# Spreading the routing weights of two expert slots with two half-height matmuls, and the expert stages' loops written out

## The chip, the cores and the metric

The kernel runs on one NeuronCore of one Trainium2 chip. The metric is the device time of one execution in microseconds, the median of several runs. A profile of one further execution is at hand; its line numbers are those of the kernel's source.

## The reference

Four stages follow one another on 4096 tokens of width 128, each ending in a residual and a layer norm. Stage 0 is a decaying linear attention with 16 heads of 8, stage 2 a causal linear attention with 16 heads of 64. Stages 1 and 3 are mixtures of experts with a shared expert, and the change lies there:

```
# stage 1: 32 experts, 8 chosen;  stage 3: 16 experts, 4 chosen;  inner width 64
hg  = einsum('nh,eih->nei', x, Wg)
hu  = einsum('nh,eih->nei', x, Wu)
act = silu(hg) * hu
y   = einsum('nei,ne,ehi->nh', act, cw, Wd)     # cw: routing weight of each token and expert
y   = y + silu(x @ Ws_g.T) * (x @ Ws_u.T) @ Ws_d.T
```

All experts are computed for all tokens; cw is zero where an expert was not chosen.

## The kernel before

The tokens are cut into 8 groups of 512 (`NG`, `GROUP`), held transposed: width on partitions, tokens along the free axis. In an expert stage a *slot* is a pair of experts, whose two inner widths of 64 fill the 128 partitions: 16 slots in stage 1 and 8 in stage 3 (`NPAIR`), and one more slot for the shared expert. Each fp32 product is made of three fp32r matmuls of 512 columns (`product`, L682 to L684: high by high, high by rest, rest by high).

For a slot TensorE does four steps (`main13`, L773 to L809): *gate* (three matmuls into bank 0 or 1), *up* (three, into bank 2 or 3), *weight* (L806, one matmul into bank 4 or 5) and *down* (three into bank 6, of the slot three places earlier, `LAG`). The weight step copies each expert's routing weight onto the 64 partitions of its inner width. Its moving operand is `CW`, which has for each token three bf16 parts of the 32 routing weights on 96 partitions; its stationary operand is `sel`, a 96 by 128 matrix of ones and zeros per slot. So the matmul is bf16, 96 rows high and 512 columns long. It waits until the bank is free, that is, until VectorE has weighed the slot two places earlier (`f_h`).

ScalarE takes the silu of gate (L1125), VectorE multiplies it by up (L1342) and then the slot before by its spread weights (`weigh`, L1317), ScalarE rounds the result (L1038) and GpSimd takes the rest (L1582), which *down* reads. Each engine's instructions stand in one hand-written order (`schedule`). The layer norm and, from stages 0 and 2, the routing of the next expert stage are cut into steps (`tail`) that are hooked into the units of the next group. So the first group of an expert stage carries the routing of the last groups of the stage before, on VectorE (`route`, L1445 to L1526), and the splitting of the expert weights.

`schedule` (L340 to L358) writes groups 0, 1, 6 and 7 of stages 1 and 3 out, and runs groups 2 to 5 in a loop of two rounds with two groups each; in the loop, waits compare with a register. Stage 2 is written out whole. `sel` is loaded once by one DMA (L623) and rounded by ScalarE in stage 0 (L1100); the parts of the routing weights are made by VectorE (L1521 to L1525), transposed by TensorE (L1007) and copied into `CW` by ScalarE (L1220).

Of the kernel before, what the change touches and what calls it, by code (L numbers as in the profile page):

```python
# [22 lines left out]
F32 = mybir.dt.float32  # L23
F32R = mybir.dt.float32r
BF16 = mybir.dt.bfloat16
# [143 lines left out]
def units_ffn(i):  # L169

    return [(s, k, 0) for k in range(NPAIR[i] + 1) for s in ("gate", "up", "weight", "down")]


# [133 lines left out]
def schedule(eng, main, tail):  # L307

    def hooked(stage, prev_stage, prev_g, prev_parity, units=None):
        steps = TAIL[prev_stage]
        if prev_stage == 2:

            if stage == 2:
                here = units or UNITS[2]
                where = [(name, here.index(u)) for name, u in TAIL2_AT]
            else:
                where = [(name, at * len(UNITS[stage]) // len(LOOP2)) for name, at in steps]  # L320
        else:
            if stage != prev_stage:

                steps = [(name, 0 if name in DRAIN else d) for name, d in steps]
            where = placed(steps, len(units or UNITS[stage]))

        def hook(u):
            for name, at in where:
                if at == u:
                    tail(prev_stage, prev_g, prev_parity, name)  # L330
        return hook

    def hooked0(where):
        def hook(u):
            for name, g, at in where:
                if at == u:
                    tail(0, g, g % 2, name)
        return hook

    for g in range(NG):  # L340
        main(0, g, g % 2, hooked0(hosted0(g)))
    for stage in range(1, 4):
        if stage == 1:
            main(1, 0, 0, hooked0([(name, g, at) for name, at, g in TAIL0_END]))
        else:
            main(stage, 0, 0, hooked(stage, stage - 1, NG - 1, 1))
        main(stage, 1, 1, hooked(stage, stage, 0, 0))
        if stage % 2 == 0:
            for g in range(2, NG - 2):
                main(stage, g, g % 2, hooked(stage, stage, g - 1, 1 - g % 2))  # L350
        else:
            with eng.Fori(0, (NG - 4) // 2) as b:
                main(stage, b * 2 + 2, 0, hooked(stage, stage, b * 2 + 1, 1))
                main(stage, b * 2 + 3, 1, hooked(stage, stage, b * 2 + 2, 0))
        main(stage, NG - 2, 0, hooked(stage, stage, NG - 3, 1))
        main(stage, NG - 1, 1, hooked(stage, stage, NG - 2, 0, LAST2 if stage == 2 else None))
    for name, _ in TAIL[3]:
        tail(3, NG - 1, 1, name)  # L358
# [23 lines left out]
def build(nc, a, out):  # L382
    with ExitStack() as ctx:
# [33 lines left out]
        w2 = w2_flat[:, :].rearrange("p (k e) -> p k e", k=3)  # L417
        sel_stage = w2_flat[0:96, 0:(NPAIR[0] + NPAIR[1]) * P]
        w2_lo = over("w2_lo", at_w2, [P, 3, H2 * D2])
# [5 lines left out]
        at_sel = -(-nc.sbuf_base // 32) * 32  # L425
        sel = [sb(f"sel{i}", [96, NPAIR[i], P], BF16) for i in range(2)]
        CW = sb("CW", [96, TOK], BF16)
        probs = sb("probs", [P, 2, 16, CH])
# [72 lines left out]
        cw = sb("cw", [P, NC, RW])  # L501
        parts = sb("parts", [P, NC, 3, RW], BF16)

# [25 lines left out]
        passed_pe, passed_sp = sem("passed_pe"), sem("passed_sp")  # L529
        init_half = sem("minus_half_ready")  # L530
        init_v, init_s2 = sem("stage0_buffers_zeroed"), sem("stage2_buffers_set")
# [80 lines left out]
        def _(sp):  # L612
# [13 lines left out]
            sp.wait_ge(sel_ready, 2)  # L626
            sp.dma_start(w2[:, :, :], a["w2"]).then_inc(d_w2, 16)
# [51 lines left out]
        def _(pe):  # L679
# [76 lines left out]
            def down(i, g, s):  # L756

                n = NPAIR[i] + 1
                pe.wait_ge(f_hl[i], g * n + s + 1)
                if s == 0 and i == 0 and isinstance(g, int) and g == 0:  # L760
                    pe.wait_ge(t_cw, NG - 2)
                    pe.wait_ge(t_sig, NG - 1)
                elif s == 0:
                    pe.wait_ge(t_r, NG * (1 + 2 * i) + g)
                product(bank[6][:, :], w_hi[i][:, s, 2, :], w_lo[i][:, s, 2, :], h_hi[:, s % 3, :],
                        h_lo[:, s % 3, :], start=(s == 0), stop=(s == n - 1)).then_inc(f_d[i], 1)

            def main13(i, g, par, hook):
# [4 lines left out]
                for u, (step, s, _) in enumerate(units_ffn(i)):  # L773
                    hook(u)
                    if u == 0:
                        if isinstance(g, int) and g == 0:

                            if i == 0:
                                pe.wait_ge(sel_ready, 2)
                                pe.wait_ge(a_mask, NG * NC * 4)  # L780
# [10 lines left out]
                    if step == "gate":  # L791
                        if isinstance(g, int) and g == 0:
                            pe.wait_ge(f_wl[i], s + 1)
                        wait(pe, f_s[i], g * n + last_use(s, n, 2) + 1)
                        product(bank[s % 2][:, :], w_hi[i][:, s, 0, :], w_lo[i][:, s, 0, :], x, x_rest)\
                            .then_inc(f_g[i], 1)
                    elif step == "up":
                        wait(pe, f_t[i], g * n + last_use(s, n, 2) + 1)
                        product(bank[2 + s % 2][:, :], w_hi[i][:, s, 1, :], w_lo[i][:, s, 1, :], x, x_rest)\
# [142 lines left out]
            def tail(stage, g, par, k):  # L942
# [57 lines left out]
                elif k == "cwT":  # L1000
                    if stage == 0 and g == 0:
                        pe.wait_ge(ident_ready, 1)
                    if stage == 0 and g == NG - 2:
                        pe.wait_ge(t_xo, NG)
                    pe.wait_ge(t_cwp, rn + 1)
                    for c in range(NC):
                        last = pe.transpose(weights_in(stage, g)[0:96, c * CH:(c + 1) * CH], parts[:, c, :, :], ident16[:, :])  # L1007
                    last.then_inc(t_cwt, 1)
# [5 lines left out]
        def _(act):  # L1014
# [25 lines left out]
            def split_weights(i, s):  # L1040
                act.activation(w_hi[i][:, s, :, :], w_f[i][:, s, :, :], ACT.Copy).then_inc(f_wh[i], 1)

# [40 lines left out]
            def main0(g, hook):  # L1083
# [6 lines left out]
                for u, unit in enumerate(list0(g)):  # L1090
# [4 lines left out]
                    if g == 1 and unit == ("upd", 2, 0):  # L1095

                        act.activation(ident16[:, :], ident, ACT.Copy).then_inc(ident_ready, 1)
                        act.wait_ge(d_sel, 16)
                        for i, c0 in ((0, 0), (1, NPAIR[0] * P)):
                            act.activation(sel[i][:, :, :].rearrange("p s m -> p (s m)"),  # L1100
                                           sel_stage[:, c0:c0 + NPAIR[i] * P], ACT.Copy).then_inc(sel_ready, 1)
                    if g == NG - 1 and unit == ("upd", 3, 0):
# [78 lines left out]
            def tail(stage, g, par, k):  # L1181
# [36 lines left out]
                elif k == "cw":  # L1218
                    act.wait_ge(t_cwt, rn + 1)
                    act.activation(CW[:, cols(g)], weights_in(stage, g)[0:96, 0:GROUP], ACT.Copy).then_inc(t_cw, 1)  # L1220

# [4 lines left out]
        def _(dve):  # L1226
# [20 lines left out]
            def split_weights(i, s):  # L1247

                dve.wait_ge(f_wh[i], s + 1)
                if s == 0:  # L1250
                    dve.wait_ge(centred, CENTRED[2 * i])
                dve.tensor_tensor(w_lo[i][:, s, :, :], w_f[i][:, s, :, :], w_hi[i][:, s, :, :].bitcast(F32),
                                  ALU.subtract).then_inc(f_wl[i], 1)
# [191 lines left out]
            def route(i, rn, part):  # L1445
# [73 lines left out]
                else:  # L1519

                    then(dve.tensor_copy(parts[:, :, 0, :], cw[:, :, :]))  # L1521
                    then(dve.tensor_tensor(cw[:, :, :], cw[:, :, :], parts[:, :, 0, :], ALU.subtract))
                    then(dve.tensor_copy(parts[:, :, 1, :], cw[:, :, :]))
                    then(dve.tensor_tensor(mr[:, :, :], cw[:, :, :], parts[:, :, 1, :], ALU.subtract))
                    dve.tensor_copy(parts[:, :, 2, :], mr[:, :, :]).then_inc(t_cwp, 1)  # L1525
                assert at[0] == ROUTE_OPS[i][part]  # L1526
# [41 lines left out]
        def _(pool):  # L1568
# [111 lines left out]

            pool.memset(rbias[1][:, :], PAD).then_inc(init_pool, 1)
            pool.memset(minus_half[:, :], -0.5).then_inc(init_half, 1)
            pool.wait_ge(init_half, 1)
# [78 lines left out]
```

## Time and profile before

| | us |
|---|---|
| median of 3 runs | 1438.93 |
| lowest and highest | 1437.9, 1440.1 |
| the profiled execution | 1432.78 |
| its span, first to last instruction | 1430.8 |
| TensorE (matmul) busy | 1347.8, 94% |
| VectorE busy | 873.1, 61% |
| ScalarE busy | 629.1, 44% |
| GpSimd busy | 373.7, 26% |
| TensorE's mean granted clock | 0.981 of full |

The shares are those of the whole span; the stages differ, and the views below are taken by stretch. By the trace, stage 1 runs from 276 to 626, stage 3 from 1205 to the end. The profile marks matmuls by start and a modelled length, and neighbours overlap: what a matmul costs is the step from its start to the next one's. A full fp32 matmul leaves two records. In the shape column, "96*128" is the height and width of the part of the array used.

### The profile page before, as it was taken

How to read it: one execution, taken by the hardware profiler on the slowest of the kernel's cores; microseconds unless marked ns; L12 is line 12 of the kernel's file. 1: busy time of each engine (PE TensorE's matmuls, PEld its weight loads, DVE VectorE, ACT ScalarE, POOL GpSimd, SP SyncE). 2: the span in 40 equal slices, each digit the busy share in tenths (PEclk: the TensorE clock that was granted, in tenths of full speed). 3: DMA queues.
4: the chain of work that ended last, by engine and by line, in shares of the span. 5: the costliest groups of instructions: out<-in, count | busy, mean ns of one | idle time of the engine just before them, and what ended most of it. 6: DMA issues, size and time to landing. Idle time of an engine off the chain costs nothing.

```text
span 1430.8 us, 28780 instructions
## 1 busy us (share of the span) xinstructions
PE 1347.8 (94%) x11058; PEld 944.3 (66%) x11058; DVE 873.1 (61%) x2079; ACT 629.1 (44%) x1140; POOL 373.7 (26%) x341
## 2 busy tenths in 40 slices
PE   7999998789999999989999999999999996799997
PEld 3656665556777777757766676666767674477775
DVE  4577778697655555545547474747475754755553
ACT  3433333254544444455535353544444431444443
POOL 1112111135656555640000000000000000256564
PEclk9999999999999999989999999999999997999999
DMA  6010000000000000010111120211111111000000
GB/s 235 6 56 1 1 2 1 1 1 1 1 1 1 0 0 1 1 50 18 37 34 40 30 45 25 49 24 46 29 41 34 36 34 34 0 9 16 7 15 15
DMA packets 27795, 34.95 MB, mean 24 GB/s; under 512 B 4016, under 2 KB 25528, under 8 KB 26936
## 3 DMA queue, kind: packets, MB, share of 16 engines
q1 hardware_dynamic: 27672, 33.25, 8.4%
q8 instruction: 84, 1.38, 0.4%
q14 instruction: 39, 0.32, 0.1%
HBM read 29.05 MB, written 4.19 MB: 23 GB/s over the span
## 4 chain that ended last, share of the span: by engine, by line
PE 62%; DVE 9%; ACT 4%; issue 3%; POOL 2%; DMA 1%; POOLq 0%; ACTq 0%; SPq 0%; DVEq 0%
PE bank L682 12%; PE bank L684 11%; PE bank L683 11%; PE bank L880 5%; PE bank L858 4%; PE bank L976 4%; PE bank L871 3%; PE bank L806 2%; PE bank L899 2%; PE bank L938 2%; PE bank L892 2%; PE bank L844 2%; PE bank L932 1%; POOL h_lo L1582 1%; ACT ft L1149 1%
## 5 line engine op out<-in xcount | busy, mean ns | idle before, releaser
L1342 DVE TENSOR_TENSOR ft<-fs,bank 128x512 f32<-128x512 f32 x192 | 132.1, 688 | 184.7 <-PE bank L684 180.0
L1125 ACT ACTIVATE fs<-bank 128x512 f32<-128x512 f32 x208 | 124.4, 598 | 269.0 <-PE bank L684 268.9
L1582 POOL TENSOR_TENSOR h_lo<-y_or_h,h_hi 128x512 fp32r<-128x512 f32 x144 | 185.4, 1290 | 216.5 <-ACT h_hi L1038 216.0
L682 PE MATMUL bank<-x_hi_r,w_hi 128*128 128x512 f32 x480 | 206.4, 430 | 12.9 <-DVE arena L1355 9.7
L684 PE MATMUL bank<-x_hi_r,w_lo 128*128 128x512 f32 x480 | 192.3, 401 | 0.0
L683 PE MATMUL bank<-x_lo,w_hi 128*128 128x512 f32 x480 | 191.4, 399 | 0.0
L1148 ACT ACTIVATE fs<-bank 128x512 f32<-128x512 f32 x128 | 77.1, 602 | 169.3 <-PE bank L684 169.3
L726 PE MATMUL bank<-arena 128*128 128x512 f32 x256 | 129.5, 619 | 3.8 <-ACT arena L1057 3.8
L1266 DVE TENSOR_TENSOR probs<-bank,cst 128x512 f32<-128x512 f32 x128 | 87.7, 690 | 63.9 <-PE bank L726 61.8
L1383 DVE TENSOR_TENSOR probs<-bank,cst 128x512 f32<-128x512 f32 x128 | 82.2, 685 | 71.0 <-PE bank L858 70.8
L682 PEld LDWEIGHTS bank<-x_hi_r,w_hi 128*128 128x128 f32 x480 | 92.4, 193 | 41.8 <-issue 13.1
L682 PE MATMUL bank<-h_hi,w_hi 128*128 128x512 f32 x208 | 113.9, 548 | 5.2 <-POOL h_lo L1582 5.1
L1576 POOL TENSOR_TENSOR x_lo<-XT,x_hi_r 128x512 fp32r<-128x512 f32 x24 | 30.9, 1287 | 328.4 <-ACT x_hi_r L1028 328.4
L684 PEld LDWEIGHTS bank<-x_hi_r,w_lo 128*128 128x128 f32 x480 | 91.8, 191 | 21.8
L683 PEld LDWEIGHTS bank<-x_lo,w_hi 128*128 128x128 f32 x480 | 92.2, 192 | 18.9 <-issue 1.2
L1582 POOL TENSOR_TENSOR h_lo<-arena,h_hi 128x512 fp32r<-128x512 f32 x64 | 82.8, 1294 | 76.9 <-ACT h_hi L1038 76.9
L1038 ACT ACTIVATE h_hi<-y_or_h 128x512 fp32r<-128x512 f32 x144 | 88.9, 623 | 19.2 <-DVE y_or_h L1317 18.1
L1679 POOL TENSOR_TENSOR rstd<-var,minus_half 128x4 f32<-128x4 f32 x32 | 34.9, 1090 | 231.1 <-DVE var L1553 231.1
L806 PE MATMUL bank<-CW,sel 96*128 96x512 bf16 (+1 forms) x192 | 76.3, 398 | 17.2 <-DVE y_or_h L1317 16.4
L1317 DVE TENSOR_TENSOR y_or_h<-ft,bank 128x512 f32<-128x512 f32 x136 | 91.9, 680 | 0.1
L1139 ACT ACTIVATE arena<-bank 128x512 f32<-128x512 f32 x64 | 34.7, 594 | 117.1 <-PE bank L880 117.1
L880 PE MATMUL bank<-probs,v 128*64 128x128 f32 x1024 | 85.1, 288 | 0.0
(196 smaller groups left out, 2621.7 us busy)
## 6 DMA issues: line engine op xcount, KB each, us to landing
arena<-den_rows SPq DMA_DIRECT2D x64, 256.0 KB, 5.6
w_ffn<-in_w SPq DMA_DIRECT2D x1, 3264.0 KB, 19.7
den_rows<-rden SPq DMA_DIRECT2D x32, 64.0 KB, 1.5
out<-XT SPq DMA_DIRECT2D x8, 256.0 KB, 2.1
XT<-in_x SPq DMA_DIRECT2D x1, 1792.0 KB, 9.2
w_ffn<-in_w SPq DMA_DIRECT2D x1, 1728.0 KB, 7.0
w<-in_w SPq DMA_DIRECT2D x1, 1536.0 KB, 6.6
w<-in_sel SPq DMA_DIRECT2D x1, 1152.0 KB, 12.5
```

What stands on the lines that cost most here:

```text
L682: pe.matmul(out_, w, x, start=start, stop=False)
L683: pe.matmul(out_, w, x_rest, start=False, stop=False)
L684: return pe.matmul(out_, w_rest, x, start=False, stop=stop)
L726: pe.matmul(b[:, :], kz[mine % 2][:, m, t0], qbd[mine % 2][:, c % NC, :, :], start=True, stop=True).then_inc(a_filled, 1)
L806: pe.matmul(bank[4 + s % 2][:, :], sel[i][:, s, :], CW[:, cols(g)], start=True, stop=True).then_inc(f_w[i], 1)
L880: last = pe.matmul(bank[4 + h][64 * i:64 * i + 64, o_], v2[:, c % 2, head, 0:D2], probs[:, c % 2, head, :], start=False, stop=True)
L1038: act.activation(h_hi[:, s % 3, :], fh[s % 3], ACT.Copy).then_inc(f_hh[i], 1)
L1125: act.activation(fs[:, s % 2, :], bank[s % 2][:, :], ACT.Silu).then_inc(f_s[i], 1)
L1266: dve.tensor_tensor(probs[:, n % 2, 4 * m:4 * m + 4, :], bank[RING0[j % len(RING0)]][:, :].rearrange("p (h t) -> p h t", h=4), mask0[:, 4 ...
L1317: dve.tensor_tensor(fh[s % 3], ft[:, s % 2, :], bank[4 + s % 2][:, :], ALU.mult).then_inc(f_h[i], 1)
L1342: dve.tensor_tensor(dst, fs[:, s % 2, :], bank[2 + s % 2][:, :], ALU.mult).then_inc(f_t[i], 1)
L1582: pool.tensor_tensor(h_lo[:, s % 3, :], fh[s % 3], h_hi[:, s % 3, :].bitcast(F32), ALU.subtract).then_inc(f_hl[i], 1)
```

## The change

- Slots are paired: `pair_of` gives the order, one slot from the first half of the experts and one from the second in turn, so that two neighbouring slots have their routing weights in different halves.
- `parts`, `CW` and `sel` are laid out in halves: partitions 0 to 47 hold three parts of 16 columns of the first half, 64 to 111 those of the second; 48 to 63 and 112 to 127 are zero padding, set once by GpSimd. `sel` has half as many matrices per stage, each with both halves.
- The weight step is issued at odd slots alone, and then as two matmuls one behind the other: rows 0 to 47 into bank 4 for the even slot, rows 64 to 111 into bank 5 for the odd one. It waits for the weighing of the slot two places before the odd one.
- `sel` is loaded by twelve small DMAs instead of one, and rounded by four ScalarE instructions instead of two. The transposes of the parts are 128 wide instead of 96.
- The loops of stages 1 and 3 are written out: all eight groups of each stage are straight code, with waits on constants.

```diff
+def pair_of(i, s):
+
+    return s if s == NPAIR[i] else s // 2 + s % 2 * (NPAIR[i] // 2)
...
-        main(stage, 1, 1, hooked(stage, stage, 0, 0))
-        if stage % 2 == 0:
-            for g in range(2, NG - 2):
-                main(stage, g, g % 2, hooked(stage, stage, g - 1, 1 - g % 2))
-        else:
-            with eng.Fori(0, (NG - 4) // 2) as b:
-                main(stage, b * 2 + 2, 0, hooked(stage, stage, b * 2 + 1, 1))
-                main(stage, b * 2 + 3, 1, hooked(stage, stage, b * 2 + 2, 0))
-        main(stage, NG - 2, 0, hooked(stage, stage, NG - 3, 1))
-        main(stage, NG - 1, 1, hooked(stage, stage, NG - 2, 0, LAST2 if stage == 2 else None))
+        for g in range(1, NG):
+            units = LAST2 if stage == 2 and g == NG - 1 else None
+            main(stage, g, g % 2, hooked(stage, stage, g - 1, 1 - g % 2, units))
...
-        CW = sb("CW", [96, TOK], BF16)
+        sel = [sb("sel0", [P, NPAIR[0] // 2, P], BF16)]
+        sb("sel_room", [P, GROUP])
+        sel.append(sb("sel1", [P, NPAIR[1] // 2, P], BF16))
+        CW = sb("CW", [P, TOK], BF16)
...
-            sp.dma_start(sel_stage, a["sel"]).then_inc(d_sel, 16)
+            for h in range(2):
+                for k in range(3):
+                    rows, at = slice(64 * h + 16 * k, 64 * h + 16 * k + 16), 32 * k + 16 * h
+                    for i, (to, first) in enumerate(((0, 0), (NPAIR[0] // 2 * P, NPAIR[0] * P))):
+                        n = NPAIR[i] // 2 * P
+                        sp.dma_start(sel_stage[rows, to:to + n], a["sel"][at:at + 16, first + h * n:first + h * n + n])\
+                          .then_inc(d_sel, 16)
...
-                    elif step == "weight" and s < n_pairs:
-                        if s == 0:
+                    elif step == "weight" and s < n_pairs and s % 2:
+                        if s == 1:
                             pe.wait_ge(t_cw, NG * i + g + 1)
                         wait(pe, f_h[i], g * n_pairs + last_use(s, n_pairs, 2) + 1)
 
-                        pe.matmul(bank[4 + s % 2][:, :], sel[i][:, s, :], CW[:, cols(g)],
-                                  start=True, stop=True).then_inc(f_w[i], 1)
+                        for h in range(2):
+                            rows = slice(64 * h, 64 * h + 48)
+                            pe.matmul(bank[4 + h][:, :], sel[i][rows, s // 2, :], CW[rows, cols(g)],
+                                      start=True, stop=True).then_inc(f_w[i], 1)
...
-                        last = pe.transpose(weights_in(stage, g)[0:96, c * CH:(c + 1) * CH], parts[:, c, :, :], ident16[:, :])
+                        last = pe.transpose(weights_in(stage, g)[:, c * CH:(c + 1) * CH],
+                                            parts[:, c, :, :, :].rearrange("p h k e -> p (h k e)"), ident16[:, :])
```

## Rows read from the trace of the kernel before

**Rows 1.** Busy time by stretch: groups 0 and 1 to 7 of stages 1, 3.

```profile
core 0: us, PE busy (x) PEld busy (x) DVE busy (x) ACT busy (x) POOL busy (x), PEclk, DMA share, GB/s
276.00:340.00 64.00, 52.28 (x223) 36.93 (x224) 55.43 (x155) 35.09 (x62) 23.38 (x25) 0.95 0.00 1
340.00:626.00 286.00, 285.02 (x1287) 214.75 (x1285) 162.11 (x264) 141.02 (x253) 169.21 (x134) 1.00 0.00 1
1205.00:1254.00 49.00, 37.03 (x135) 24.35 (x136) 30.88 (x84) 18.40 (x32) 12.41 (x10) 0.85 0.00 1
1254.00:1420.00 166.00, 161.29 (x732) 118.28 (x730) 86.25 (x139) 76.46 (x138) 95.60 (x78) 1.00 0.03 12
```

**Rows 2.** Timeline, TensorE, stage 1: first weight matmul of groups 5, 6, 7.

```profile
503.29 0.39 PE L806 MATMUL bank<-CW,sel 96*128 x1
...
544.27 0.39 PE L806 MATMUL bank<-CW,sel 96*128 96x512 bf16 x1
...
585.26 0.39 PE L806 MATMUL bank<-CW,sel 96*128 96x512 bf16 x1
```

**Rows 3.** Timeline, TensorE, stage 3: first weight matmul of groups 3, 4, 6, 7.

```profile
1300.91 0.39 PE L806 MATMUL bank<-CW,sel 96*128 x1
...
1324.62 0.39 PE L806 MATMUL bank<-CW,sel 96*128 x1
...
1372.03 0.39 PE L806 MATMUL bank<-CW,sel 96*128 96x512 bf16 x1
...
1395.53 0.39 PE L806 MATMUL bank<-CW,sel 96*128 96x512 bf16 x1
```

**Rows 4.** Timeline, TensorE, one slot of stage 1 in its steady run.

```profile
559.75 0.40 PE L684 MATMUL bank<-x_hi_r,w_lo 128*128 128x512 f32 x1
559.99 0.39 PE L806 MATMUL bank<-CW,sel 96*128 96x512 bf16 x1
560.03 0.58 PE L682 MATMUL bank<-h_hi,w_hi 128*128 128x512 f32 x1
560.45 0.40 PE L683 MATMUL bank<-h_lo,w_hi 128*128 128x512 f32 x1
...
562.30 0.39 PE L806 MATMUL bank<-CW,sel 96*128 96x512 bf16 x1
```

**Rows 5.** Timeline, TensorE, stage 2: half-height matmuls (64*128), then bf16 transposes.

```profile
988.82 0.28 PE L858 MATMUL bank<-w,arena 64*128 64x128 f32 x2
988.93 0.39 PE L858 MATMUL bank<-q_extra,arena 64*128 64x128 f32 x4
989.25 0.42 PE L1007 MATMUL bank<-ident,parts 128*96 128x128 bf16 x4
...
989.34 0.33 PE L1007 MATMUL bank<-ident,parts 128*96 128x128 bf16 x3
...
989.40 0.28 PE L1007 MATMUL bank<-ident,parts 128*96 128x128 bf16 x2
...
989.60 0.45 PE L871 MATMUL bank<-arena,S 64*64 64x128 f32 x8
```

**Rows 6.** Timeline, TensorE, stage 2: full-array matmuls of 512 columns around half-width ones.

```profile
905.98 0.40 PE L684 MATMUL bank<-x_hi_r,w_lo 128*128 128x512 f32 x1
906.30 0.69 PE L899 MATMUL bank<-v,cst 128*64 128x68 f32 x16
906.93 0.50 PE L682 MATMUL bank<-w_hi,x_hi_r 128*128 128x512 f32 x1
907.26 0.39 PE L683 MATMUL bank<-w_lo,x_hi_r 128*128 128x512 f32 x1
```

**Rows 7.** Waits of TensorE in stage 3, 1254 to 1420: total us, times, longest.

```profile
PE bank L938 <- POOL rstd L1679: 2.4, 7, 0.4
PE bank L682 <- POOL h_lo L1582: 2.2, 6, 1.2
```

**Rows 8.** Waits in group 0 of stage 1, and the DMA queue's `sel` row.

```profile
PE bank L806 <- DVE y_or_h L1317: 9.9, 7, 2.9
```

```profile
8.57 0.49 SPq L623 DMA_DIRECT2D w<-in_sel  x1
```

More of the change, by code:

```diff
@@ L417, in build @@
         w2 = w2_flat[:, :].rearrange("p (k e) -> p k e", k=3)
-        sel_stage = w2_flat[0:96, 0:(NPAIR[0] + NPAIR[1]) * P]
+        sel_stage = w2_flat[:, 0:(NPAIR[0] + NPAIR[1]) // 2 * P]
         w2_lo = over("w2_lo", at_w2, [P, 3, H2 * D2])
@@ L425, in build @@
         at_sel = -(-nc.sbuf_base // 32) * 32
-        sel = [sb(f"sel{i}", [96, NPAIR[i], P], BF16) for i in range(2)]
-        CW = sb("CW", [96, TOK], BF16)
+        sel = [sb("sel0", [P, NPAIR[0] // 2, P], BF16)]
+        sb("sel_room", [P, GROUP])
+        sel.append(sb("sel1", [P, NPAIR[1] // 2, P], BF16))
+        CW = sb("CW", [P, TOK], BF16)
         probs = sb("probs", [P, 2, 16, CH])
@@ L501, in build @@
         cw = sb("cw", [P, NC, RW])
-        parts = sb("parts", [P, NC, 3, RW], BF16)
+        parts = sb("parts", [P, NC, 2, 4, RW // 2], BF16)
         mask0 = cst[:, C_MASK0:C_LAMQ].rearrange("p (h t) -> p h t", h=H0)
@@ L529, in build @@
         passed_pe, passed_sp = sem("passed_pe"), sem("passed_sp")
-        init_half = sem("minus_half_ready")
+        init_half, init_parts = sem("minus_half_ready"), sem("weight_parts_padded")
         init_v, init_s2 = sem("stage0_buffers_zeroed"), sem("stage2_buffers_set")
@@ L764, in down @@
                     pe.wait_ge(t_r, NG * (1 + 2 * i) + g)
-                product(bank[6][:, :], w_hi[i][:, s, 2, :], w_lo[i][:, s, 2, :], h_hi[:, s % 3, :],
+                k = pair_of(i, s)
+                product(bank[6][:, :], w_hi[i][:, k, 2, :], w_lo[i][:, k, 2, :], h_hi[:, s % 3, :],
                         h_lo[:, s % 3, :], start=(s == 0), stop=(s == n - 1)).then_inc(f_d[i], 1)
@@ L778, in main13 @@
                             if i == 0:
-                                pe.wait_ge(sel_ready, 2)
+                                pe.wait_ge(sel_ready, 4)
                                 pe.wait_ge(a_mask, NG * NC * 4)
@@ L794, in main13 @@
                         wait(pe, f_s[i], g * n + last_use(s, n, 2) + 1)
-                        product(bank[s % 2][:, :], w_hi[i][:, s, 0, :], w_lo[i][:, s, 0, :], x, x_rest)\
+                        product(bank[s % 2][:, :], w_hi[i][:, pair_of(i, s), 0, :], w_lo[i][:, pair_of(i, s), 0, :], x, x_rest)\
                             .then_inc(f_g[i], 1)
@@ L1005, in tail @@
                     pe.wait_ge(t_cwp, rn + 1)
+                    if stage == 0 and g == 0:
+                        pe.wait_ge(init_parts, 1)
                     for c in range(NC):
-                        last = pe.transpose(weights_in(stage, g)[0:96, c * CH:(c + 1) * CH], parts[:, c, :, :], ident16[:, :])
+                        last = pe.transpose(weights_in(stage, g)[:, c * CH:(c + 1) * CH],
+                                            parts[:, c, :, :, :].rearrange("p h k e -> p (h k e)"), ident16[:, :])
                     last.then_inc(t_cwt, 1)
@@ L1040, in split_weights @@
             def split_weights(i, s):
-                act.activation(w_hi[i][:, s, :, :], w_f[i][:, s, :, :], ACT.Copy).then_inc(f_wh[i], 1)
+                k = pair_of(i, s)
+                act.activation(w_hi[i][:, k, :, :], w_f[i][:, k, :, :], ACT.Copy).then_inc(f_wh[i], 1)
             def widen(g, k):
@@ L1097, in main0 @@
                         act.activation(ident16[:, :], ident, ACT.Copy).then_inc(ident_ready, 1)
[L1098 to L1101, printed above, removed]
+                        act.wait_ge(d_sel, 192)
+                        for i, c0 in ((0, 0), (1, NPAIR[0] // 2 * P)):
+                            for rows in (slice(0, 48), slice(64, 112)):
+                                act.activation(sel[i][rows, :, :].rearrange("p s m -> p (s m)"),
+                                               sel_stage[rows, c0:c0 + NPAIR[i] // 2 * P], ACT.Copy).then_inc(sel_ready, 1)
                     if g == NG - 1 and unit == ("upd", 3, 0):
@@ L1219, in tail @@
                     act.wait_ge(t_cwt, rn + 1)
-                    act.activation(CW[:, cols(g)], weights_in(stage, g)[0:96, 0:GROUP], ACT.Copy).then_inc(t_cw, 1)
+                    act.activation(CW[:, cols(g)], weights_in(stage, g)[:, 0:GROUP], ACT.Copy).then_inc(t_cw, 1)
             schedule(act, main, tail)
@@ L1251, in split_weights @@
                     dve.wait_ge(centred, CENTRED[2 * i])
-                dve.tensor_tensor(w_lo[i][:, s, :, :], w_f[i][:, s, :, :], w_hi[i][:, s, :, :].bitcast(F32),
+                k = pair_of(i, s)
+                dve.tensor_tensor(w_lo[i][:, k, :, :], w_f[i][:, k, :, :], w_hi[i][:, k, :, :].bitcast(F32),
                                   ALU.subtract).then_inc(f_wl[i], 1)
@@ L1519, in route @@
                 else:
[L1521 to L1525, printed above, removed]
+                    cwh = cw[:, :, :].rearrange("p c (h k) -> p c h k", h=2)
+                    mrh = mr[:, :, :].rearrange("p c (h k) -> p c h k", h=2)
+                    then(dve.tensor_copy(parts[:, :, :, 0, :], cwh))
+                    then(dve.tensor_tensor(cwh, cwh, parts[:, :, :, 0, :], ALU.subtract))
+                    then(dve.tensor_copy(parts[:, :, :, 1, :], cwh))
+                    then(dve.tensor_tensor(mrh, cwh, parts[:, :, :, 1, :], ALU.subtract))
+                    dve.tensor_copy(parts[:, :, :, 2, :], mrh).then_inc(t_cwp, 1)
                 assert at[0] == ROUTE_OPS[i][part]
@@ L1681, in _ @@
             pool.memset(rbias[1][:, :], PAD).then_inc(init_pool, 1)
+            pool.memset(parts[:, :, :, 3, :], 0.0).then_inc(init_parts, 1)
             pool.memset(minus_half[:, :], -0.5).then_inc(init_half, 1)
```

4 lines of the change are left out of this document (2 added, 2 removed).

## The prediction

> **What bounds the kernel now.** I read the busy time by stretch first [rows 1]. In groups 1 to 7 of stage 1 TensorE is busy 285.02 of 286.00 us at the full clock of 2.4 GHz (granted clock 1.00), VectorE 162.11. So every step of TensorE there is on the path, and work on the others is hidden. In stage 3 it is 161.29 of 166.00 us, nearly the same. The first groups are different: 52.28 of 64.00 and 37.03 of 49.00, with VectorE busy 55.43 of 64.00 in the first of them. There TensorE waits at the weight step for the weighing, 9.9 us in seven waits [rows 8].
>
> Next come the starts of the first weight matmul of each group. In stage 1 a group takes 544.27 - 503.29 = 40.98 us in the loop and 585.26 - 544.27 = 40.99 written out [rows 2]. In stage 3 it takes 1324.62 - 1300.91 = 23.71 in the loop and 1395.53 - 1372.03 = 23.50 outside [rows 3] (the other groups of each kind agree).
>
> Then the steps from start to start. Between fp32r matmuls of 512 columns: from 560.45 to 562.30 are eight steps, 1.85 / 8 = 0.231 us. Around the weight matmul, from 559.75 over 559.99 and 560.03 to 560.45, three steps take 0.70, of which two are ordinary; so the weight matmul costs 0.70 - 0.46 = 0.24 us [rows 4]. (Its record and the next one's start lie 0.04 apart and the following step is 0.42; only the sum means something.)
>
> **The change part by part.**
>
> *Removed.* For each pair of slots two weight matmuls, 2 x 0.24 = 0.48 us of TensorE. There are 16 slots x 8 groups + 8 x 8 = 192 of them, hence 96 pairs.
>
> *Added: the pair itself.* Do two half-height matmuls run side by side? Stage 2 has such matmuls. At 988.82 and 988.93 two records start together each time, one for the upper and one for the lower 64 rows, into different banks [rows 5]: the counts go up by two at each step of 0.11 us. So I let the new pair overlap too: 0.24 us for both, plus 0.01 for a second start a little later.
>
> *Added: going into half height and out again.* This is what decides. The fp32r products before and after the pair use the full array. The trace shows no switch between fp32r of 512 columns and half-height bf16; the nearest rows are these.
> - In: from L684 at 905.98 to the half-width L899 at 906.30 is 0.32 us, where 0.23 is the ordinary step [rows 6]. That is 0.09 more.
> - Out: two pair steps of 0.11 should separate 988.93 from the next full-height matmul, but it starts at 989.25, after 0.32: 0.10 more [rows 5].
> - The first stationary matrix after a switch isn't loaded ahead. After L899, L682 to L683 takes 907.26 - 906.93 = 0.33 us instead of 0.23 [rows 6]: 0.10 more, for an fp32r matrix of 128 columns. For bf16, the first transpose after the switch takes 989.34 - 989.25 = 0.09 where the next takes 0.06 [rows 5]: 0.03 to 0.04 more. The pair pays the bf16 one going in, the product behind it the fp32r one.
>
> Round trip: 0.09 + 0.04 + 0.10 + 0.10 = 0.33 us. The pair costs 0.25 + 0.33 = 0.58 us against 0.48 before: **+0.10 us per pair**. Bounds: with nothing for the bf16 load, and all else as in the rows, 0.25 + 0.29 = 0.54, +0.06. With the pair's own load priced like fp32r's 0.10, 0.25 + 0.39 = 0.64, +0.16; I count it once, as the two tiles' records of rows 5 start together. I take 0.10, near the middle, because the bf16 row is the one of the same type. Below nothing it goes only if the switch is not paid at all; that is a rival below.
>
> The Trainium skill, on the page TensorEngine Tiling (Array Packing), section Tiling Modes, states that changing the tiling mode drains the engine, whereas changing only the tile does not. By that rule alone the pair would lose what is saved or more; the rows above agree with it, with 0.09 to 0.10 us at each change of mode.
>
> *What of it is on the path.* Stage 1, groups 1 to 7: 7 x 8 = 56 pairs, all of it, as TensorE never rests: 56 x 0.10 = 5.6 us. Stage 3, groups 1 to 7: 28 pairs. There TensorE waits once or so per group for GpSimd's rest of the hidden values, and once for its power of the norm, 2.2 and 2.4 us in all, about 0.35 each [rows 7]. Both waits end work that starts from an earlier gate product, with a weight step of TensorE between. A TensorE that needs 0.10 more on the way waits 0.10 less. So two of four pairs per group are absorbed, 7 x 2 x 0.10 = 1.4 us remain. The two first groups hold 12 pairs; VectorE paces most of them, so I count half, 6 x 0.10 = 0.6 us. Sum: +7.6 us.
>
> *Loops written out.* Stage 3: four groups at 23.71 become like those at 23.50, -0.21 each, -0.8 us. Stage 1: nothing, as its looped and straight groups agree to 0.01 us. More code is fetched; the straight groups of before show no such gap.
>
> *Moved waits.* The weight step of an even slot no longer waits, and the odd one waits for the weighing of slot s-2 as before, behind the same nine product matmuls; so it does not start later. VectorE gets the even slot's weights one slot later, but weighs slot s-1 only after the multiply of slot s which starts only when the same up product is done. That multiply covers the pair, which needs 0.25 us plus some of the 0.39 us length of a matmul [rows 4]. This costs nothing. If that cover failed, VectorE would be late by some 0.1 us at odd slots, and ScalarE's rounding, which first waits for the next gate product, would still hide it. Behind the new wait stand down, gate and up of TensorE; in the first groups they wait no longer than now, since VectorE sets the pace. The wait for the routing weights of the group (`t_cw`) moves one slot later, which can only help.
>
> *Loading `sel`.* Twelve issues at 0.49 us instead of one [rows 8], 5.4 us more on the DMA queue, ahead of stage 1's weights and of stage 2's. Stage 1's weights are first read near the end of stage 0, which lasts to 276 us. The four roundings have as many columns as the two before, on an idle ScalarE in stage 0. The zero padding is set at the start, the strided parts have as many elements, the transposes as many columns. All nothing; without that cover the queue would cost its 5.4 us once.
>
> Total: 7.6 - 0.8 = **+6.8 us**. The profiled execution (1432.78 us, its span 1430.8) would become 1439.6, the median of 1438.93 becomes 1445.7 us. Profile and median differ by 6 us; I carry the difference over.
>
> **The rivals.**
> - *The switch is free for this pair* (faster). Then 0.48 becomes 0.25, -0.23 per pair; over 56 + 14 + 6 to 96 pairs that is -17 to -22 us, and -0.8 for the loops: about 1419 us. It decides from a round trip under 0.23 us. For it: the 96-row bf16 matmul between fp32r products costs nothing beyond its 512 columns [rows 4], and half-height records do start together [rows 5]. Against it: both kinds of switch in the rows cost 0.09 to 0.10 each way. The Trainium skill, on the page TensorE: Matmul & The Clock Gate, Part 3, has tiles of one array start some 4 ns apart and take little more than one matmul; by that alone this rival would be right, and rows 5 agree within stage 2's blocks.
> - *The pair does not overlap* (the change doesn't do what it says, and pays for the switch): 0.24 more per pair, 0.34 x 76 pairs = 26 us, about 1464. Against it stand the common starts of rows 5.
> - *About nothing*: the round trip comes near 0.23, since load and drain overlap each other, or the two tiles are run as ordinary full-height matmuls, one behind the other, with no switch. Then 0.48 stays 0.48 and the loops give 0.8: 1438 us, up to 1441.
>
> **How the numbers follow.** Forecast +4 to +15 us: 0.70. The low end is 76 pairs x 0.06 - 0.8 = +3.8, the high end 96 x 0.16 - 0.8 = +14.6. Switch free: 0.13. No overlap: 0.05. About nothing: 0.12. The measurement tells 0.2% (2.9 us) from no change; by that, slower is 0.70 + 0.05 = 0.75, same 0.12, faster 0.13. The range takes in the forecast with its bounds and the case of about nothing, 0.82 together: 1437 to 1455 us.
>
> **What would show each step.** In the profile after, the weight matmuls should be 192 with shape 48*128 or 64*128, in pairs that start 0.01 us apart. From the L684 before a pair to the pair 0.32 us, from L682 behind it to L683 0.33. A stage 1 group should take 40.99 + 8 x 0.10 = 41.8 us, a stage 3 group 23.50 + 0.2 = 23.7. I am wrong if a stage 1 group takes under 40.9 (the switch is free or cheap), or over 43 (no overlap). Of the loops I am wrong if the groups 2 to 5 of stage 3 do not fall in line with groups 1 and 6.

## The result, and the profile after

The changed kernel takes 1441.76 us (median of 20 runs, 1438.23 to 1445.9), the kernel before in the same comparison 1436.51 us (20 runs, 1431.61 to 1440.12). The ratio is 1.0036, with a 95% interval of 1.0024 to 1.0047: 5.2 us longer, as against 6.8 forecast. That is 0.36% slower, clear of the 0.2% that the measurement can tell. (The forecast started from 1438.93 us, the median of 3 runs; with 20 runs the kernel before stands 2.4 us lower.) Two later executions, 2581.55 us in `loops_out` and 3216.22 us in a repeat of the changed kernel, were slow ones and stand in no ratio or mean below.

The page of the changed kernel, its first lines (busy time, share of the span, instructions; the granted clock in 40 slices):

```profile
span 1442.2 us, 27794 instructions
...
PE 1358.3 (94%) x11058; PEld 947.8 (66%) x11058; DVE 872.8 (61%) x2079; ACT 630.5 (44%) x1142; POOL 374.5 (26%) x342
...
PEclk9999999899999999999999999999999997899999
```

TensorE has as many matmuls as before, 11058, and is busy 1358.3 us instead of 1347.8. By stretch (the first groups and groups 1 to 7 of stages 1 and 3, as in [rows 1]):

```profile
282.00:344.00 62.00, 52.40 (x219) 36.95 (x218) 53.92 (x152) 32.94 (x60) 23.17 (x24) 0.91 0.00 1
344.00:631.00 287.00, 287.00 (x1286) 212.50 (x1285) 161.66 (x263) 139.35 (x251) 169.01 (x137) 1.00 0.00 1
1216.00:1264.00 48.00, 35.86 (x127) 23.59 (x128) 29.62 (x82) 17.18 (x30) 10.53 (x9) 0.81 0.00 1
1264.00:1432.00 168.00, 162.53 (x740) 118.61 (x738) 86.87 (x140) 78.48 (x140) 97.85 (x79) 1.00 0.03 12
```

TensorE still sets the pace of stage 1: 287.00 busy of 287.00. Now the pair itself, in the timeline of TensorE (start, length, line, operands, count), beside [rows 4]:

```profile
344.72 0.40 PE L690 MATMUL bank<-x_hi_r,w_lo 128*128 128x512 f32 x1
345.05 0.39 PE L815 MATMUL bank<-CW,sel 48*128 48x512 bf16 x2
345.37 0.50 PE L688 MATMUL bank<-h_hi,w_hi 128*128 128x512 f32 x1
345.70 0.39 PE L689 MATMUL bank<-h_lo,w_hi 128*128 128x512 f32 x1
```

Two records start at 345.05, and the step to the next product is 0.32: this looks as if the halves ran side by side (`same_half` below tests it). The step before the pair is 0.33, where 0.24 stood before the weight matmul of [rows 4]. The three steps are 0.98 us, of which two ordinary ones are 0.46: the pair costs 0.52 us. (The 0.33 from L688 to L689 says nothing by itself, as that step is 0.42 behind the full-height weight matmul of [rows 4]; here too only the sum counts.) The two weight matmuls that it replaces cost 0.48 [rows 4].

The first weight step of groups 5, 6 and 7 of stage 1, and of groups 3, 4, 6, 7 of stage 3 (compare [rows 2, 3]):

```profile
510.47 0.39 PE L815 MATMUL bank<-CW,sel 48*128 48x512 bf16 x2
...
551.82 0.39 PE L815 MATMUL bank<-CW,sel 48*128 48x512 bf16 x2
...
593.18 0.39 PE L815 MATMUL bank<-CW,sel 48*128 48x512 bf16 x2
...
1314.86 0.39 PE L815 MATMUL bank<-CW,sel 48*128 48x512 bf16 x2
...
1338.41 0.39 PE L815 MATMUL bank<-CW,sel 48*128 48x512 bf16 x2
...
1385.52 0.39 PE L815 MATMUL bank<-CW,sel 48*128 48x512 bf16 x2
...
1409.07 0.39 PE L815 MATMUL bank<-CW,sel 48*128 48x512 bf16 x2
```

A group of stage 1 takes 41.35 us where it took 40.99, +0.36 or 0.045 per pair. In stage 3 all groups take 23.55; before they took 23.71 in the loop and 23.50 outside. Groups 1 to 7 (the *steady groups*) give +2.5 us in stage 1 and about -0.5 in stage 3, with the loops: **+2.0 us** of the 5.2. The rest lies in no steady group; the experiments come back to it.

The loading of `sel` is as costed: twelve issues in 5.59 us on the DMA queue instead of 0.49 [rows 8], and the load of stage 1's weights right behind.

```profile
8.92 5.59 SPq L628 DMA_DIRECT2D w<-in_sel  x12
14.56 0.42 SPq L630 DMA_DIRECT2D w_ffn<-in_w  x1
```

### The profile page after: what moved, and what is told of

Read it like the earlier page. It is cut to its first block, busy times and chain, and to the rows that moved or that the text cites. A ratio compares the mean times of both kernels' runs of the same rounds, so it can differ in the third digit from the quotient of the medians.

```text
span 1442.2 us, 27794 instructions
## 1 busy us (share of the span) xinstructions
PE 1358.3 (94%) x11058; PEld 947.8 (66%) x11058; DVE 872.8 (61%) x2079; ACT 630.5 (44%) x1142; POOL 374.5 (26%) x342
## 4 chain that ended last, share of the span: by engine, by line
PE 63%; DVE 8%; ACT 3%; issue 3%; POOL 3%; DMA 0%; POOLq 0%; SPq 0%; DVEq 0%; ACTq 0%
PE bank L688 13%; PE bank L690 11%; PE bank L689 11%; PE bank L889 5%; PE bank L867 4%; PE bank L985 4%; PE bank L880 3%; PE bank L908 2%; PE bank L947 2%; POOL h_lo L1599 2%; PE bank L901 2%; PE bank L853 2%; PE bank L815 2%; PE bank L941 1%; PE bank L896 1%
## 5 line engine op out<-in xcount | busy, mean ns | idle before, releaser
L688 PE MATMUL bank<-x_hi_r,w_hi 128*128 128x512 f32 x480 | 202.7, 422 | 15.8 <-DVE arena L1370 9.5
L689 PE MATMUL bank<-x_lo,w_hi 128*128 128x512 f32 x480 | 192.4, 401 | 0.0
L688 PEld LDWEIGHTS bank<-x_hi_r,w_hi 128*128 128x128 f32 x480 | 92.6, 193 | 46.6 <-issue 13.3
L689 PEld LDWEIGHTS bank<-x_lo,w_hi 128*128 128x128 f32 x480 | 92.7, 193 | 19.9 <-issue 1.2
L688 PE MATMUL bank<-h_hi,w_hi 128*128 128x512 f32 x208 | 93.4, 449 | 5.0 <-POOL h_lo L1599 4.6
L690 PE MATMUL bank<-h_hi,w_lo 128*128 128x512 f32 x208 | 83.2, 400 | 0.0
```

What stands on the lines that cost most here:

```text
L688: pe.matmul(out_, w, x, start=start, stop=False)
L689: pe.matmul(out_, w, x_rest, start=False, stop=False)
L690: return pe.matmul(out_, w_rest, x, start=False, stop=stop)
```

## The experiments

The theory: going into half height and out again (a *stay* in that mode) costs TensorE 0.28 us a time (0.52 less one weight matmul of 0.24), and the overlap saves only 0.22 to 0.24. The rivals: the order of the slots and the moved waits cost the time; the loops do; the loading in stage 0 does.

**The loops alone** (`loops_out`, and again beside later kernels as `loops_out_again`):

```diff
-            with eng.Fori(0, (NG - 4) // 2) as b:
-                main(stage, b * 2 + 2, 0, hooked(stage, stage, b * 2 + 1, 1))
-                main(stage, b * 2 + 3, 1, hooked(stage, stage, b * 2 + 2, 0))
...
+        for g in range(1, NG):
+            units = LAST2 if stage == 2 and g == NG - 1 else None
+            main(stage, g, g % 2, hooked(stage, stage, g - 1, 1 - g % 2, units))
```

> The kernel before with its loops in stages 1 and 3 written out, nothing else. Theory (the loops cost only in stage 3): groups 2 to 5 of stage 3 fall from 23.71 to 23.50 us, stage 1 stays at 40.99 per group, the whole is 0.8 us shorter than before. Rival (more code to fetch, or another pace of waits, costs something): 2 us or more longer, with new idle time of TensorE in groups 2 to 5.

> As loops_out, beside first_together on the same chip. Written out loops alone: -0.6 to -0.8 us against before by its trace, which the interval can't tell from nothing; first group of stage 3 near 43.9 us by the first theory, anywhere between 43.9 and 47 by the rival.

Ratio to before 1.0004 (0.9983 to 1.0025), and 0.9991 (0.9974 to 1.0009) the second time. The weight steps that open groups 5 and 6 of stage 1, 4 and 5 of stage 3:

```profile
508.63 0.39 PE L799 MATMUL bank<-CW,sel 96*128 96x512 bf16 x1
...
549.62 0.39 PE L799 MATMUL bank<-CW,sel 96*128 96x512 bf16 x1
...
1329.85 0.39 PE L799 MATMUL bank<-CW,sel 96*128 96x512 bf16 x1
...
1353.34 0.39 PE L799 MATMUL bank<-CW,sel 96*128 96x512 bf16 x1
```

40.99 and 23.49 us: the trace shows the gain of 0.2 per looped group of stage 3 and nothing in stage 1, as expected. The ratios can't tell 0.8 us from nothing. So the changed kernel's groups have +0.36 in stage 1 and +0.06 in stage 3 from the pairs. This trace's first silu of stage 1 stands at 282.3 us, with the old loading of `sel`; before it stood at 277.7, in the changed kernel at 281.7 and in its repeat at 281.6. `first_apart` below, which has the twelve loads, is at 278.3. So either loading occurs with either time: the shift is the variation of single executions, and the rival of stage 0 falls. In `loops_out_again` the first group of stage 3 took 43.95 us.

**The changed kernel again** (`after_again`, no edit):

> The changed kernel once more, for a second trace of it. Theory: +5 us against before; a group of stage 1 again takes 41.35 us, one of stage 3 23.55. If the 4 us that its first trace has more in stage 0 belong to the change (the twelve small loads), they are there again; if they are the variation of one execution, stage 0 is back near 277.7 us or lies elsewhere.

1.0040 (1.0024 to 1.0055); groups of 41.35 and 23.55 us, the same to 0.01.

**Pairs in full height** (`full_height`): same order, same waits, no second mode. (Each slot gets the sum of both halves' weights. The second part of the edit clears `sel`'s padding rows, which the changed kernel never reads; the cut lines wait for that.)

```diff
-                            rows = slice(64 * h, 64 * h + 48)
+                            rows = slice(0, 112)
...
+            for t in sel:
+                pool.memset(t[:, :, :], 0.0).then_inc(init_parts, 1)
```

> The changed kernel, but both matmuls of a pair use rows 0 to 111 (padded with zeros), so they run in the full array's mode, one behind the other; each slot gets the weights of both halves added, so the values are others. Theory (the switch of mode costs what the overlap saves, and a little more): no switch, two matmuls of 0.24 us, a group of stage 1 takes 40.99 us and the whole is like the kernel with its loops written out, about 1 us under before. Rival (the new order and the moved waits cost it): a group stays at 41.35, the whole at +5 us.

1.0003 (0.9987 to 1.0020). The timeline of one pair, and the openings of groups 5 and 6:

```profile
346.73 0.40 PE L690 MATMUL bank<-x_hi_r,w_lo 128*128 128x512 f32 x1
346.97 0.61 PE L815 MATMUL bank<-CW,sel 112*128 112x512 bf16 x2
347.22 0.58 PE L688 MATMUL bank<-h_hi,w_hi 128*128 128x512 f32 x1
347.65 0.39 PE L689 MATMUL bank<-h_lo,w_hi 128*128 128x512 f32 x1
...
510.24 0.39 PE L815 MATMUL bank<-CW,sel 112*128 112x512 bf16 x1
...
551.06 0.39 PE L815 MATMUL bank<-CW,sel 112*128 112x512 bf16 x1
```

Three steps take 0.92 us; less two ordinary ones, the two matmuls cost 0.46, against 0.52 for the half-height pair. A group takes 40.82: less than 41.35 and even less than 40.99. In stage 3 it takes 23.43, where the changed kernel takes 23.55. So in the steady groups the order and the moved waits cost nothing, and the mode does: 7 x 0.53 + 7 x 0.12 = 4.6 us between the two kernels.

**The halves apart** (`halves_apart`): each half-height matmul in its own slot, two switches for one.

```diff
-                    elif step == "weight" and s < n_pairs and s % 2:
+                    elif step == "weight" and s < n_pairs:
...
-                        for h in range(2):
-                            rows = slice(64 * h, 64 * h + 48)
+                        rows = slice(64 * (s % 2), 64 * (s % 2) + 48)
```

> The changed kernel, but each half-height matmul is issued in its own slot, as the weight step was before: no overlap, and two switches where there was one. Theory: each slot pays 0.24 us and its own round trip of 0.28: a group of stage 1 takes 40.99 + 16 x 0.28 = 45.5 us, one of stage 3 up to 25.7, the whole is 45 to 50 us longer than before. Rival (the switch is nearly free and the loss lies in the order): a group of stage 1 stays under 42 us.

1.0290 (1.0261 to 1.0320), 42 us longer by this ratio and 43.7 by the medians (of only 4 runs here). One half alone, and the openings of groups 5 and 6 of stage 1, 5 and 6 of stage 3:

```profile
344.96 0.40 PE L690 MATMUL bank<-x_hi_r,w_lo 128*128 128x512 f32 x1
345.29 0.39 PE L813 MATMUL bank<-CW,sel 48*128 48x512 bf16 x1
345.61 0.50 PE L688 MATMUL bank<-h_hi,w_hi 128*128 128x512 f32 x1
345.94 0.39 PE L689 MATMUL bank<-h_lo,w_hi 128*128 128x512 f32 x1
...
525.40 0.39 PE L813 MATMUL bank<-CW,sel 48*128 48x512 bf16 x1
...
570.90 0.39 PE L813 MATMUL bank<-CW,sel 48*128 48x512 bf16 x1
...
1370.33 0.39 PE L813 MATMUL bank<-CW,sel 48*128 48x512 bf16 x1
...
1395.23 0.39 PE L813 MATMUL bank<-CW,sel 48*128 48x512 bf16 x1
```

A single half costs the same 0.98 - 0.46 = 0.52 us as the pair. A group of stage 1 takes 45.50 us: (45.50 - 40.99) / 16 = 0.28 us per switch. In stage 3 it is 24.90, 1.41 for eight switches: there a part is taken up by waits that TensorE had anyway. The whole came 1 to 3 us under the expected 45.

**Both in one half** (`same_half`; the even and the odd slot get the same weights) and **the pair twice** (`pair_twice`):

```diff
# same_half
-                            rows = slice(64 * h, 64 * h + 48)
+                            rows = slice(0, 48)
# pair_twice
+                        for k in range(2):
...
-                                      start=True, stop=True).then_inc(f_w[i], 1)
+                                                 start=True, stop=True)
+                                if k:
+                                    last.then_inc(f_w[i], 1)
```

> The changed kernel, but both matmuls of a pair use rows 0 to 47, so the even and the odd slot get the same weights and the values are others. Same switch of mode, same waits, but no two tiles. Theory (the two halves really overlap): each pair takes one matmul more, 0.22 to 0.24 us; a group of stage 1 goes from 41.35 to 43.2 us, the whole to 20 us or so above before. Rival (the common starts are only how the profile records them, and the halves run one after the other in any case): a group of stage 1 stays at 41.35.

> The changed kernel with each pair issued twice, one behind the other, in one stay in half-height mode. Theory (a switch costs 0.28 us once, a pair 0.24): 0.22 to 0.24 us more per pair, a group of stage 1 takes 43.2 us. So a pair behind another costs half of two full-height matmuls. Rival (each pair pays its own price, as it would if loads or tiles were the cost and not the switch): 0.5 us more, a group of stage 1 takes 45.5 us.

1.0167 (1.0135 to 1.0199) and 1.0173 (1.0149 to 1.0198). First `same_half`:

```profile
347.68 0.40 PE L690 MATMUL bank<-x_hi_r,w_lo 128*128 128x512 f32 x1
348.00 0.60 PE L815 MATMUL bank<-CW,sel 48*128 48x512 bf16 x2
348.54 0.50 PE L688 MATMUL bank<-h_hi,w_hi 128*128 128x512 f32 x1
348.87 0.39 PE L689 MATMUL bank<-h_lo,w_hi 128*128 128x512 f32 x1
```

The openings of its groups 5 and 6:

```profile
520.37 0.39 PE L815 MATMUL bank<-CW,sel 48*128 48x512 bf16 x1
...
563.46 0.39 PE L815 MATMUL bank<-CW,sel 48*128 48x512 bf16 x1
```

And `pair_twice`, whose four records hold the place of two:

```profile
348.30 0.40 PE L690 MATMUL bank<-x_hi_r,w_lo 128*128 128x512 f32 x1
348.62 0.61 PE L816 MATMUL bank<-CW,sel 48*128 48x512 bf16 x4
349.16 0.50 PE L688 MATMUL bank<-h_hi,w_hi 128*128 128x512 f32 x1
349.49 0.39 PE L689 MATMUL bank<-h_lo,w_hi 128*128 128x512 f32 x1
```

Both take 0.54 us from the first weight matmul to L688, where the pair takes 0.32: 0.22 more. Groups of stage 1 take 43.09 and 43.10 us, (43.09 - 41.35) / 8 = 0.22 per pair. So two matmuls in one half do run one behind the other, and two in different halves really overlap; and a second pair in the same stay costs 0.22 us, the price of one matmul. The overlap is worth 0.22 and one stay costs 0.28. By these numbers two different pairs in one stay should be worth it, an estimate: 0.28 + 0.24 + 0.22 = 0.74 us, against 4 x 0.24 = 0.96. They would need two more banks; that wasn't tried.

**The rest, in the first group of stage 3.** The steady groups explain 2.0 us of 5.2. In the traces of the changed kernel the first group of stage 3 lasts 46.2 to 47.2 us from silu to silu, before and in `loops_out` 43.9 to 44.0. I formed a theory: the moved waits put TensorE's rests elsewhere in that group, so that its half clock falls on products that matter. `first_apart` undoes the pairing in this one group:

```diff
-                    elif step == "weight" and s < n_pairs and s % 2:
+                    elif step == "weight" and s < n_pairs and (s % 2 or i == 1 and g == 0):
...
-                        for h in range(2):
+                        for h in range(2) if not (i == 1 and g == 0) else (s % 2,):
```

> The changed kernel, but in the first group of stage 3 alone the halves are issued apart, each in its own slot with the wait of the kernel before. Theory (there the moved waits put TensorE's rests elsewhere, and its half clock falls on the dense products at the end of the group; full height with the same order shows it too): the group takes about 44 us instead of 46.2 to 47.2, the whole is 2 to 3 us under the changed kernel, although it has four switches more. Rival (where the half clock falls is chance): the group stays at 46 us or more, or is longer by the switches.

1.0021 (1.0009 to 1.0032), and 44.6 us in that group: as the theory said. (The first silu of its stage 1 is the one at 278.3 us.) But `full_pairs`, the old layout with two full-height matmuls together from group 1 on, has the first groups as they were:

```diff
# on the kernel with its loops written out
+                    elif step == "weight" and s < n_pairs and (s % 2 or g == 0):
...
+                        for t in (s,) if g == 0 else (s - 1, s):
+                            pe.matmul(bank[4 + t % 2][:, :], sel[i][:, t, :], CW[:, cols(g)],
+                                      start=True, stop=True).then_inc(f_w[i], 1)
```

> The kernel with its loops written out and the old layout of 96 rows; from group 1 on in both stages the two full-height weight matmuls of two slots are issued together at the odd slot; in the first groups each in its own slot. Theory (two bf16 matmuls behind one another cost 0.02 us less than apart, and nothing is lost in the first groups): a group of stage 1 takes 40.82 us, of stage 3 23.43, the whole is 2 us under before. Rival (no gain beside the loops): 40.99 and 23.49, 0 to 1 us under before.

It takes 1.0001 (0.9988 to 1.0014) of before, with the steady groups at the expected 40.82 and 23.43. That first group with unmoved waits took 46.9 us. The busy time of that group, `loops_out` first:

```profile
1214.20:1258.10 43.90, 33.68 (x125) 22.00 (x125) 28.90 (x81) 17.30 (x31) 10.85 (x9) 0.88 0.00 1
```

and in `full_pairs`, the same instructions:

```profile
1208.10:1255.00 46.90, 36.72 (x125) 24.74 (x125) 28.79 (x81) 17.29 (x31) 12.11 (x10) 0.80 0.00 1
```

The granted clock is 0.80 instead of 0.88, TensorE busy 3 us longer, VectorE the same. So this group can last 3 us longer without any change to its instructions. I ran the theory against chance, on one chip: the changed kernel, `first_apart` again, and `first_together`, which is `loops_out` with its two matmuls issued together in this group alone (`n_pairs and (s % 2 or not (g == 0 and i == 1))`).

> The changed kernel, beside the next one on the same chip. First theory (waits moved in the first group of stage 3 shift the half clock there): 5 us above before, 2 to 3 above the next kernel, with a lower granted clock. Rival (where the half clock falls is chance, as full_pairs had 46.87 us in that group with unmoved waits): the two differ by less than 1 us, if their granted clocks are alike.

> As first_apart, for a second interval and a second trace. First theory: 2 to 3 us under the changed kernel on the same chip, a granted clock higher by 0.001 to 0.002, the first group of stage 3 under 45 us. Rival: within 1 us of it, and that group anywhere between 44 and 47 us.

> The kernel with its loops written out and the old full-height matmuls, each in its own slot, but in the first group of stage 3 alone the two matmuls of two slots are issued together at the odd slot, with the moved wait. First theory: 2 to 3 us above the kernel with its loops written out, at a lower granted clock. Rival: within 1 us of it.

The ratios are 1.0026 (1.0009 to 1.0042), 1.0035 (1.0019 to 1.0051) and 1.0005 (0.9987 to 1.0024), the medians 1440.76, 1440.89 and 1438.79 us, with 1436.99 for `loops_out_again`. This time the group of `first_apart` took 48.0 us:

```profile
1217.70:1265.70 48.00, 39.01 (x125) 24.66 (x125) 28.93 (x81) 17.29 (x30) 12.16 (x10) 0.79 0.00 1
```

`first_apart` is no faster than the changed kernel on this chip: the medians differ by 0.1 us, at the same mean clock of 0.9771. Over all runs, on several chips, the mean of 24 runs of `first_apart` is 1.2 us below that of 42 of the changed kernel (0.1 to 2.2). So the 2 to 3 us of the theory are not there; about 1 us may be. `first_together` does not decide. Its median is 1.8 us above `loops_out_again`, between the theory's 2 to 3 and the rival's 1, and 12 runs each leave room for about -3 to +6. Its first group of stage 3 is long, at the clock that `loops_out` had in its short one:

```profile
1209.20:1255.60 46.40, 34.01 (x126) 22.66 (x126) 29.10 (x81) 17.18 (x31) 11.79 (x10) 0.88 0.00 1
```

In single executions this group lasts 43.9 and 46.9 us with the same instructions (`loops_out`, `full_pairs`), and 44.6 and 48.0 in two of `first_apart`. A lower granted clock goes with the longer one in both cases (0.88 and 0.80, 0.83 and 0.79), but not in `first_together`. Whether the moved waits cost anything in this group stays open.

What the runs do say: each has its mean granted clock. Within a kernel, a run whose clock is 0.001 lower is 0.8 us longer (a least-squares line through all runs, one slope and one level for each kernel). The levels are compared at equal clock, which takes out whatever a change does to the clock. Beside them stands what the steady groups differ by in the traces:

| | at equal clock, us | steady groups, us |
|---|---|---|
| changed kernel less before | +3.1, 0.5 either way | +2.0 |
| `loops_out` less before | +0.1, 0.6 either way | -0.8 |
| changed kernel less `loops_out` | +3.0, 0.6 either way | +2.9 |
| changed kernel less `full_height` | +5.0, 0.8 either way | +4.6 |
| `full_height` less before | -1.9, 0.8 either way | -2.5 |
| `full_pairs` less before | -2.1, 0.7 either way | -2.5 |
| `first_together` less `loops_out` | +0.9, 0.8 either way | 0 |

The third and fourth rows carry the argument: where only the pairing with its layout differs, or only the mode, the steady groups account for the whole. The second row shows that the written-out loops give the whole nothing that can be seen, although their steady groups are 0.8 us shorter; where that goes is open.

The clock itself differs: its mean is 0.9791 in 85 runs of before and 0.9768 in 42 of the changed kernel, 0.0023 x 0.8 us / 0.001 = 1.8 us, if the slope within a kernel holds between kernels too. So 5 us are 2.9 of the pairs in the steady groups, 0.1 of the loops, 1.8 of lower clock, and 0.1 of all else, the first groups among it. Why the clock is lower is open. It did not come with the loops: `loops_out` has 0.9791 too. It is 0.9748 in `full_height` and 0.9768 in `full_pairs`, which both issue their weight matmuls together but never change the mode, and 0.9790 in `first_together`.

## Why the prediction was right, and where it missed, point by point

- **What bounds the kernel**: held. TensorE sets the steady groups, and in stage 1 the whole price of a pair came through: 8 x 0.045 = 0.36 us a group, where the three steps give 0.04 per pair.
- **The pair overlaps, and the switch costs more than the overlap saves**: held, and it decides the sign. `same_half` shows the overlap, `full_height` and `halves_apart` the switch. The Trainium skill, page TensorEngine Tiling (Array Packing), section Tiling Modes, says that a change of mode drains the engine and a change of tile doesn't; `halves_apart` and `pair_twice` agree, with 0.28 us for a stay and only one matmul's 0.22 for a second pair in it.
- **Price per pair, +0.10 us**: mis-sized. It is +0.045, under the low bound of +0.06 that I had given. The pair costs 0.52 us where I had 0.58, and a stay 0.28 where I had 0.33. Step by step, beside the full-height weight matmul of [rows 4]: going in adds 0.33 - 0.24 = 0.09, as taken. From the pair to L689 it is 0.65 us against 0.46, so 0.19 more, where I had 0.20 for the way out and the reload of the fp32r matrix together. The trace does not split these two, so the reload's 0.10 is not shown by itself. What was not there is the 0.04 for the bf16 load going in, and the 0.01 for the second start; the last 0.01 is rounding. The forecast of 41.8 us for a stage 1 group was 0.45 too long.
- **Stage 3 absorbs two pairs of four**: held, at the two places that I had named. Four pairs at 0.045 make 0.18, of which 0.06 came through; two pairs make 0.09. In group 6 of the changed kernel the first and last pair cost 0.52 us as in stage 1. The second costs 0.76 where `loops_out` has 0.77 for its two matmuls, as both kernels wait there for the hidden rest (the weights of the product that reads it are loaded at 1390.07, 0.06 after the rest is done; in `loops_out` at 1383.51, 0.06 after it too). The third stands between the matmul on the squares (L941) and the one that reads the power of the norm (L947), and their distance is the same, 5.37 and 5.38 us in `loops_out`:

```profile
1390.90 1.02 PE L941 MATMUL bank<-cst,sq 128*128 128x1 f32 x8
1396.27 1.16 PE L947 MATMUL bank<-cst,rstd 128*128 128x128 f32 x8 [0.45 <-POOL rstd L1696]
...
1384.37 1.02 PE L925 MATMUL bank<-cst,sq 128*128 128x1 f32 x8
1389.75 1.16 PE L931 MATMUL bank<-cst,rstd 128*128 128x128 f32 x8 [0.29 <-POOL rstd L1672]
```

  The totals of the waits mislead here. Groups 1 to 7 of stage 3, the changed kernel first, then `loops_out`, beside [rows 7]:

```profile
PE bank L947 <- POOL rstd L1696: 3.2, 7, 0.5
PE bank L688 <- POOL h_lo L1599: 1.4, 2, 1.2
...
PE bank L931 <- POOL rstd L1672: 2.1, 7, 0.3
```

  The wait for the power grew although its pair is absorbed: it is counted from the end of the record before it, so the way out of the pair's mode stands in it. Of the six waits for the hidden rest in [rows 7], four are of 0.2 us, one in each looped group, and they are gone in `loops_out` without any pair; the one of 1.2 stands near the end of the program in both kernels. So those four went with the loops, and were not what the pairs used up, as I had counted.
- **Loops**: 0.2 us per looped group in stage 3, nothing in stage 1, as said. That the whole gets 0.8 us shorter by it was not borne out: `loops_out` lies 0.1 above before at equal clock (0.6 either way).
- **`sel`, DMA issues, padding, moved waits in the steady groups**: nothing, as said.
- **The first groups, +0.6 us, and nothing said of the clock**: this is the step that missed most. The clock is 1.8 us, and it had no term in the sum. The first groups and all else beside the loops come to 0.1, with 0.6 either way, so 0.6 can't be told from nothing.
- **The total is in part luck**: +6.8 against +5.2 is closer than its terms. The pairs of the steady groups were put at 7.0 and are 2.9, 4 us too dear. The loops' gain of 0.8, which the whole does not show, and the 1.8 of lower clock lay the other way. With the measured price per pair and all else as taken, the sum would have been 56 x 0.045 + 14 x 0.045 + 6 x 0.045 - 0.8 = +2.6 us. The sign and the cause were right; that the forecast's +4 to +15 was met hangs on the clock.
- **The rivals**: a free switch would have given a stage 1 group of about 39 us, no overlap about 43 to 44; the first trace's 41.35 rules out both.

## What to carry to other kernels

Half-height tiles ran side by side here, but between full-array matmuls each stay in the other mode had a price of 0.28 us. With 512 columns one pair wins back only 0.22, so one pair per stay loses. By the estimate above two pairs in one stay would gain; no run has tried that with real work. Two bf16 matmuls behind each other in full height were cheaper than the half-height pair (0.46 against 0.52 us). And where a difference is a few us, compare runs at equal granted clock before explaining it from single traces: the first group of stage 3 varied by 3.4 us between two executions of one kernel (44.6 and 48.0).

## What the runs showed that I had not expected

- A half-height matmul alone costs as much as a pair (0.52 us), and a second pair behind the first only 0.22: nothing beyond the matmul itself shows for its loads.
- The looped groups of stage 3 have a wait of 0.2 us of TensorE for GpSimd's hidden rest that the straight ones do not have; in stage 1, where TensorE never rests, they cost nothing.
- Two full-height bf16 matmuls together cost 0.46 us, apart 0.48: 40.82 us per group against 40.99. `full_pairs` keeps this and the written-out loops, 2.1 us under before at equal clock; its median is 0.7 us under (1436.59 against 1437.29), which the interval does not tell from nothing, so no version here beats the kernel before for sure.
